# Attention gates of four batches fetched from DRAM, the feed-forward gate multiplied into the shared down weights, two-tensor forms in the normalisations, and a new call order

## The edit

The attention gates of batches 4 to 7 are read from DRAM instead of being spread by PE. The gate `gb` is multiplied into the shared down weights by GpSimd, once for each batch, and VectorE's product behind the down matmuls goes. The normalisations and their `+ EPS` become `scalar_tensor_tensor`. The lists of all four engines are reordered, with three of the four `rest(2)` gone. The number of `busy` matmuls stays 15.

```diff
-    gate_rows = nc.dram_tensor("gate_rows", (2, B, D), F32).ap()
+    gate_rows = nc.dram_tensor("gate_rows", (3, B, D), F32).ap()
...
@@ block.sync
-            sp.dma_start(gate_rows.rearrange("h b d -> b h d"), grow[0:B, D:3 * D]...
+            sp.dma_start(gate_rows.rearrange("h b d -> b h d"), grow[0:B, :]...
             sp.wait_ge(grow_out, 16)
+            sp.dma_start(ga_all[:, SPREAD:B, :].rearrange("p b d -> p (b d)"),
+                         gate_rows[0, SPREAD:B].rearrange("b d -> (b d)").partition_broadcast(P)).then_inc(ga_in, 16)
             for h, (whole, landed) in enumerate(((gb_all, gb_all_in), (gabo, gabo_in))):
...
@@ block.gpsimd
-                pool.wait_ge(ga_ready, 1 + b // 4)
+                if b < SPREAD:
+                    pool.wait_ge(ga_ready, 1)
+                else:
+                    pool.wait_ge(ga_in, 16)
                 nc.gpsimd.tensor_tensor(wv[:, b, 0:D], ga_all[:, b, :], wvo[:], ALU.mult)
...
+            def shared_weights(b):
+                if b == 0:
+                    pool.wait_ge(shared_in, 32)
+                    pool.wait_ge(gb_all_in, 16)
+                if b >= 2:
+                    pool.wait_ge(shdown_done, b - 1)
+                nc.gpsimd.tensor_tensor(wdg[b % 2][:], wdn[:, SHD:].rearrange("p (f d) -> p f d", f=FB),
+                                        gb_all[:, b:b + 1, :].to_broadcast([P, FB, D]), ALU.mult).then_inc(wdg_ready, 1)
...
             weights(3)
-            weights(4)
-            weights(5)
             rstd1_of(2)
-            weights(6)
-            weights(7)
             first_bias()
             rstd1_of(4)
             residual(0)
             residual(1)
+            shared_weights(0)
             residual(2)
             residual(3)
+            weights(4)
+            rstd(0)
             residual(4)
...
             rows(4)
+            shared_weights(6)
+            shared_weights(7)
             rstd(7)
             rows(5)
...
@@ block.vector
-                    done = nc.vector.tensor_scalar(xn1[s][:, t * D:(t + 1) * D], x_all[:, g, :], mv1[:, g, 0:1],
-                                                   rstd1[:, g:g + 1], ALU.subtract, ALU.mult)
+                    done = nc.vector.scalar_tensor_tensor(
+                        out=xn1[s][:, t * D:(t + 1) * D], in0=x_all[:, g, :], scalar=mv1[:, g, 0:1],
+                        in1=rstd1[:, g:g + 1].to_broadcast([P, D]), op0=ALU.subtract, op1=ALU.mult)
...           # the same in norm2, var1 and var2
-            def gated(b):
-                ...
-                nc.vector.tensor_tensor(shg[s][:]..., bank[7][:, L:2 * L]..., gb_all[:, b:b + 1, :]..., ALU.mult)
             def base_of(b):
-                dve.wait_ge(shg_ready, b + 1)
-                nc.vector.tensor_tensor(pay[:, ..., BASE:BASE + D], x1[...], shg[b % 2][:]..., ALU.add)
+                dve.wait_ge(shdown_done, b + 1)
+                nc.vector.tensor_tensor(pay[:, ..., BASE:BASE + D], bank[7][:, L:2 * L]..., x1[...], ALU.add)
...
-            norm1(2)
-            norm1(3)
             var1(4)
+            norm1(2)
+            masked(0)
+            norm1(3)
...
@@ block.tensor
             merge()
+            modulation(0)
             t1(0)
-            modulation(0)
             busy(2)
-            spread(0)
-            busy(1)
+            spread()                # 4 matmuls instead of 8 in two calls
             modulation(1)
-            spread(1)
+            busy(3)
             project(0)
             t1(1)
             scores(0)
             busy(2)
             project(1)
+            t1(2)
             attend(0)
+            t1(3)
             scores(1)
-            t1(2)
-            busy(2)
             project(2)
...
@@ def down
                 pe.wait_ge(shact_ready, b + 1)
+                pe.wait_ge(wdg_ready, b + 1)
-                                                wdn[:, SHD + f * D:SHD + (f + 1) * D], start=(f == 0), stop=(f == FB - 1))
+                                                wdg[s][:, f, :], start=(f == 0), stop=(f == FB - 1))
...
             rest(2)
             turned(0, h2_read=8)
-            rest(2)
             gate_up(0)
             turned(1)
-            rest(2)
+            down_out(0)
             turned(2)
             gate_up(1)
-            down_out(0)
             turned(3)
...
-            turned(5)
-            rest(2)
             turned(6)
+            gate_up(5)
             down_out(4)
-            gate_up(5)
```

More of the change, by code:

```diff
@@ L34 @@
 RING = 4
+SPREAD = 4
 EPS = 1e-5
@@ L186, in adaln_block @@
         acts = [sb(f"acts{s}", [P, FB * L]) for s in range(2)]
-        shg = [sb(f"shg{s}", [P, L]) for s in range(2)]
+        wdg = [sb(f"wdg{s}", [P, FB, D]) for s in range(2)]
         win = sb("win", [P, NV, ROW])
@@ L428, in _ @@
             residual(1)
+            shared_weights(0)
             residual(2)
             residual(3)
+            weights(4)
+            rstd(0)
             residual(4)
-            rstd(0)
             rstd1_of(6)
+            residual(5)
             rstd(1)
-            residual(5)
+            weights(5)
+            weights(6)
+            residual(6)
+            weights(7)
+            residual(7)
             rstd(2)
-            residual(6)
-            residual(7)
+            shared_weights(1)
             rstd(3)
+            shared_weights(2)
             rstd(4)
             rows(0)
+            shared_weights(3)
+            shared_weights(4)
             rows(1)
@@ L496, in merge_out, with ga_out @@
                 nc.scalar.copy(wvo[:], bank[3][:, D:2 * D]).then_inc(merge_ready, 1)
[L498 to L501, removed]
+            def ga_out():
+                act.wait_ge(spread_done, 1)
+                nc.scalar.copy(ga_all[:, 0:SPREAD, :].rearrange("p b d -> p (b d)"), bank[5][:]).then_inc(ga_ready, 1)
             def h_out(b):
@@ L613, in silu_out @@
                     nc.scalar.activation(sge[v % 2][:, P:F], bank[4][:, P:F], ACT.Silu).then_inc(silu_e_ready, 1)
+            bias_out()
             merge_out()
-            bias_out()
             h_out(0)
-            ga_out(0)
-            ga_out(1)
+            ga_out()
             q_out(0)
@@ L626, in _ @@
             gate_out(1)
+            h_out(2)
             gate2_out(1)
             vo_out(1)
-            h_out(2)
+            h_out(3)
             q_out(2)
             gate_out(2)
-            h_out(3)
             gate2_out(2)
@@ L647, in _ @@
             h2_out(1)
-            score_out(0)
-            score2_out(0)
-            xs_out(0)
             shared_silu(1)
             h2_out(2)
+            q_out(5)
+            score_out(0)
+            gate_out(5)
+            score2_out(0)
+            gate2_out(5)
+            xs_out(0)
+            vo_out(5)
+            shared_silu(2)
+            h2_out(3)
             score_out(1)
-            q_out(5)
             score2_out(1)
-            gate_out(5)
             xs_out(1)
[L658 to L661, removed]
             shared_silu(3)
+            h2_out(4)
             score_out(2)
@@ L665, in _ @@
             xs_out(2)
-            h2_out(4)
             h_out(6)
+            shared_silu(4)
             score_out(3)
+            h_out(7)
             score2_out(3)
-            shared_silu(4)
+            xs_out(3)
             q_out(6)
-            xs_out(3)
             gate_out(6)
@@ L675, in _ @@
             vo_out(6)
-            h_out(7)
+            score_out(4)
+            score2_out(4)
+            xs_out(4)
             q_out(7)
-            score_out(4)
             gate_out(7)
-            score2_out(4)
+            h2_out(5)
             gate2_out(7)
-            xs_out(4)
-            h2_out(5)
             vo_out(7)
-            shared_silu(5)
             score_out(5)
             score2_out(5)
+            xs_out(5)
+            shared_silu(5)
             h2_out(6)
-            xs_out(5)
-            shared_silu(6)
-            h2_out(7)
             score_out(6)
             score2_out(6)
+            shared_silu(6)
             xs_out(6)
+            h2_out(7)
+            weights_out(0)
+            score_out(7)
             shared_silu(7)
-            weights_out(0)
+            score2_out(7)
             weights_out(1)
+            xs_out(7)
             weights_out(2)
             weights_out(3)
-            score_out(7)
-            score2_out(7)
-            xs_out(7)
             xt_out(0)
@@ L712, in _ @@
             weights_out(6)
+            silu_out(3)
             xt_out(4)
-            silu_out(3)
             weights_out(7)
             silu_out(4)
+            xt_out(5)
             weights_out(8)
-            xt_out(5)
             xt_out(6)
             silu_out(5)
+            weights_out(9)
             xt_out(7)
-            weights_out(9)
             silu_out(6)
+            xt_out(8)
             weights_out(10)
-            xt_out(8)
-            xt_out(9)
             silu_out(7)
             weights_out(11)
+            xt_out(9)
```

(272 more changed lines are left out.)

64 lines of the change are left out of this document (29 added, 35 removed).

## The computation

```python
mod = (silu(c) @ wmod).reshape(8, 6, 1, 128)
sa, ca, ga, sb, cb, gb = (mod[:, k] for k in range(6))
ga, gb = (2 * (g >= 0) - 1) * maximum(abs(g), 0.25)      # for g in ga, gb
h = layernorm(x) * (1 + ca) + sa
x = x + ga * attention(h)       # q, k, v, a gate by row, state decayed by row, @ Wo + bo
h = layernorm(x) * (1 + cb) + sb
top = argmax(h @ gate_w.T); score = sigmoid(max(h @ gate_w.T))
x = x + gb * (swiglu_shared(h) + swiglu_expert[top](h * score))
```

## Where the time went without the edit

| | |
|---|---|
| median of 3 runs (lowest, highest) | 110.44 us (110.24, 110.72) |
| the profiled execution, its own time and its span | 110.39 us, 108.7 us |
| PE busy | 97.6 us, 90% |
| VectorE (DVE) busy | 78.9 us, 73% |
| GpSimd (POOL) busy | 63.3 us, 58% |
| ScalarE (ACT) busy | 60.8 us, 56% |
| mean granted TensorE clock | 0.985 |

### Profiler output for the unedited kernel

One profiled execution on the slowest core, in us unless ns is written; L12 is line 12 of the kernel. 1 busy time (PEld: TensorE's weight loads), 2 busy tenths in 40 slices (PEclk: granted clock), 3 DMA queues, 4 the chain that ended last, 5 costly groups with the idle time before them and its releaser, 6 DMA issues.

```text
span 108.7 us, 2700 instructions
## 1 busy us (share of the span) xinstructions
PE 97.6 (90%) x721; PEld 89.9 (83%) x721; DVE 78.9 (73%) x353; ACT 60.8 (56%) x175; POOL 63.3 (58%) x104
## 2 busy tenths in 40 slices
PE   5999897899999999999899898999999999999500
PEld 5789796799999999999787886989899999999300
DVE  1399999999997777789889799663566566666700
ACT  0434776576649277765525855663777667763100
POOL 7937979496227354672385075356346676666750
PEclk9999999999999999999999999999999999999995
DMA  2895769999970312312032388068899401110000
GB/s 56 214 317 168 207 252 282 363 327 368 395 329 3 145 59 95 145 73 79 0 145 112 91 260 314 31 174 242 244 356 333 168 30 36 31 48 25 27 1 0
DMA packets 12022, 17.78 MB, mean 164 GB/s; under 512 B 1545, under 2 KB 10268, under 8 KB 11752
## 3 DMA queue, kind: packets, MB, share of 16 engines
q1 hardware_dynamic: 9880, 13.20, 37.6%
q0 software_dynamic: 1760, 4.21, 10.6%
q10 hardware_dynamic: 368, 0.20, 1.0%
HBM read 10.77 MB, written 6.25 MB: 157 GB/s over the span
## 4 chain that ended last, share of the span: by engine, by line
PE 63%; POOL 12%; DVE 11%; issue 4%; SPq 3%; DMA 2%; POOLq 1%; ACT 1%; DVEq 0%
PE bank L1560 15%; PE bank L1586 9%; PE bank L1531 7%; PE bank L1510 7%; PE bank L1518 6%; POOL wvog L361 3%; SPq L283 3%; PE bank L1474 3%; PE bank L1546 2%; POOL rstd L349 2%; DMA win<-table 2%; PE bank L1422 2%; PE bank L1435 2%; PE bank L1417 2%; PE bank L1448 2%
## 5 line engine op out<-in xcount | busy, mean ns | idle before, releaser
L1560 PE MATMUL bank<-xt,w_now 128*128 128x128 f32 x184 | 24.7, 277 | 0.2 <-ACT xt L602 0.2
L392 POOL DMA_INDIRECT table<-pay,pos x16 | 16.0, 1002 | 13.3 <-DVE pos L946 9.6
L409 POOL DMA_INDIRECT out<-yg,number x18 | 17.6, 978 | 10.4 <-issue 7.1
L1560 PEld LDWEIGHTS bank<-xt,w_now 128*128 128x128 f32 x184 | 22.3, 191 | 0.3 <-issue 0.3
L1061 DVE TENSOR_TENSOR acte<-bank,sge 128x256 f32<-128x256 f32 x22 | 9.3, 424 | 11.8 <-PE bank L1586 9.1
L1586 PE MATMUL bank<-wdn,acte 128*128 x92 | 14.7, 282 | 0.5 <-DVE again L1051 0.4
L609 ACT ACTIVATE sge<-bank 128x256 f32<-128x256 f32 x22 | 8.5, 384 | 11.7 <-PE bank L1560 11.7
L593 ACT COPY w_now<-wgu 128x512 f32 x23 | 13.8, 613 | 1.0 <-issue 1.0
L1586 PEld LDWEIGHTS bank<-wdn,acte 128*128 128x128 f32 x92 | 12.2, 191 | 1.4 <-issue 1.0
L388 POOL TENSOR_TENSOR rstd<-ve,mhalf 128x2 f32<-128x2 f32 x8 | 5.9, 732 | 7.6 <-DVE ve L894 7.6
L1531 PE MATMUL bank<-wdn,acts 128*128 128x128 f32 x64 | 8.8, 281 | 0.9 <-DVE acts L954 0.5
(11 more groups left out here) (176 smaller groups left out, 230.8 us busy)
## 6 DMA issues: line engine op xcount, KB each, us to landing
win<-table SPq DMA_DIRECT2D x23, 192.5 KB, 4.0
wgu<-w_gu SPq DMA_DIRECT2D x1, 2048.0 KB, 14.2
table<-fill SPq DMA_DIRECT2D x1, 1540.0 KB, 9.8
pay<-gb_all SPq DMA_DIRECT2D x2, 512.0 KB, 4.3
wdn<-w_down SPq DMA_DIRECT2D x1, 1024.0 KB, 15.0
x_all<-x SPq DMA_DIRECT2D x3, 256.0 KB, 5.1
gb_all<-gate_rows SPq DMA_DIRECT2D x1, 512.0 KB, 3.9
gabo<-gate_rows SPq DMA_DIRECT2D x1, 512.0 KB, 4.7
```

The lines of the kernel that those rows point to most:

```text
L392: nc.gpsimd.indirect_dma_start(table, bass.IndirectOffsetOnAxis(pos[:, t:t + 1], 0), pay[:, t, lo:hi], None, element_offset=lo).then_inc(s ...
L409: nc.gpsimd.indirect_dma_start(out_rows, bass.IndirectOffsetOnAxis(at, 0), yg[:, v, :], None, bounds_check=NT * P - 1, oob_is_err=False).t ...
L1560: done = nc.tensor.matmul(to[:, n * P:(n + 1) * P], w_now[k][:, n * P:(n + 1) * P], xt[:, k * P:(k + 1) * P], start=True, stop=True)
```

## On the chip

Run time went up by 1.0%.

The kernel after takes 111.94 us (median of 11 runs), the kernel before, run beside it, 110.72 us. The ratio is 1.0102, with a 95% interval of 1.0074 to 1.0130: slower by 1.0%, where 107.9 us had been forecast. Times are medians of all runs, but ratios leave out the executions that fell in a slower state of the chip, so a ratio can differ from the quotient of its two medians. The profiled execution took 111.71 us, its span is 109.9 us (before: 110.39 and 108.7).

A forecast was written before the change was run, and what follows sets the result against it. PE was taken as the busiest engine, without gap from 25 to 40 us, so time is won only ahead, behind batch 7 and in PE's waits. 1.4 + 0.8 + 0.45 = 2.65 us, from 110.44 to 107.8, taken as 107.9 us (106.5 to 109.6).

The forecast's parts named there:

- The start: 1.4 us: Ahead of PE's full stretch (25 to 40 us): PE's idle, about 1.0 us, and removed filler and spread together gain 1.4 us.
- the 2.9 us that the new forms were to give VectorE: 16 normalisations at about 290 ns instead of 473 were to give VectorE 2.9 us.
- The two-tensor form takes about 290 ns: VectorE's normalisations: the new form takes about 290 ns instead of 473, no longer held up by GpSimd.
- Three VectorE products less between 50 and 60 us: Three removed products of 422 ns, there and just behind, partly beside waits for the activations: counted as 0.8 us.
- The call lists count nothing: No term for the new order; 25 to 50 us counted nothing, PE's work being the same; other fillers nothing.
- The filler of 0.45 us at the late windows: In front of the first late window's matmuls, on the chain; its removal counts in full, 0.45 us.
- The strongest way to the other side: GpSimd's new products delay roots or scatters 0.4 us per batch, costing 3.2 us: 111.0 us; slower by over 0.5%: 0.08.

## Review

### Why the prediction was wrong

The kernel was forecast to go from 110.44 to 107.9 us and went 1.0% the other way, to 111.94 us beside 110.72. The main cause: two parts of the change that the sum counted as a gain or as nothing, GpSimd's products with the shared down weights and the new call lists, each cost at least about as much as the one part that helps, the gates by way of DRAM, brings. Put alone into the kernel before, the DRAM gates took it to 109.52 us (ratio 0.9888) and the products took it to 112.22 us (1.0128). The new lists, with the DRAM gates and without the products, took it to 111.21 us (1.0051), so they cost 1.6% over the old lists. Going on from there, the two-tensor forms add 0.1% (1.0065) and the products 0.4% (1.0102); neither step is clear of its intervals. Going the other way, all new operations with the old lists are at 1.0168, and the new lists then cost nothing. The costs don't add, as they delay the same event: the turn (transpose) of the second late window on PE, behind which each kernel of the table takes 34.6 to 35.4 us more. In the table `t2` is the second normalisation's transpose on PE, the root is GpSimd's reciprocal root (`rstd`), and a load is a window's read from the table in DRAM.

| starts, us, in each one's profile | first `t2` | root of batch 7 | second `gate_up` | first late load | second late window on PE | span |
|---|---|---|---|---|---|---|
| before | 24.09 | 55.42 | 66.15 | 70.44 | 73.79 | 108.7 |
| after | 22.86 | 55.98 | 67.76 | 70.63 | 75.30 | 109.9 |
| DRAM gates alone | 23.03 | 54.42 | 65.13 | 69.40 | 72.71 | 107.3 |
| products alone | 24.32 | 57.20 | 67.68 | 71.56 | 75.93 | 110.7 |
| DRAM gates and new lists | 22.50 | 55.04 | 66.98 | 69.97 | 74.28 | 109.7 |
| all new operations, old lists | 23.69 | 57.17 | 67.66 | 71.56 | 75.32 | 109.9 |

Not all of the 1.5 us by which the kernel after is late at this event comes from work put in the wrong place. The load of the second late window is issued 0.19 us later than before (71.45 against 71.26 us) but takes 3.72 us where before it took at most 2.53, and PE stands 0.97 us for it. Why it takes longer is not shown.

Step by step:

- *The start: 1.4 us, since VectorE and GpSimd are relieved ahead of the stretch where PE is full.* Right in direction and nearly in size at that place, but partly by luck: the first second-normalisation transpose comes 1.23 us earlier (22.86 against 24.09), and the 2.9 us that the new forms were to give VectorE are no part of it. With the DRAM gates alone, without the new forms, it comes 1.06 us earlier (23.03) and the microsecond is kept to the end; the chain of waits there has 1.70 us of GpSimd's gate products instead of 3.4 us. With the DRAM gates and the new lists, again without the new forms, it comes at 22.50 us. In the kernel after it was handed back between 24 and 38 us: PE waits 0.6 us for batch 1's second normalisation, which now stands in VectorE's list behind the first normalisations of batches 6 and 7, and the stretch of 25 to 40 us has 0.84 us of idle in place of none.
- *The two-tensor form takes about 290 ns, as GpSimd no longer holds it up.* This step failed. The form took 459 and 438 ns on the mean, where the old one took 473 and 379. It is stretched in the same way when a GpSimd instruction with tensor inputs runs beside it. The timeline after, both engines:

```profile
24.66 0.77 POOL L390 TENSOR_TENSOR x_all<-x_all,gabo 128x256 f32<-128x256 f32 x1
24.77 1.27 DVE L878 SCALAR_TENSOR_TENSOR xn<-x,mv,rstd 128x128 f32<-128x128 f32 x2
25.40 0.50 POOL L368 TENSOR_TENSOR wvog<-ga_all,wvo 128x128 f32<-128x128 f32 x1
...
27.48 0.73 POOL L399 TENSOR_TENSOR wdg<-wdn,gb_all 128x256 f32<-128x256 f32 x1
28.27 0.58 DVE L878 SCALAR_TENSOR_TENSOR xn<-x,mv,rstd 128x128 f32<-128x128 f32 x2
```

  The pair takes 1.27 us beside GpSimd and 0.58 us, 290 ns each, once GpSimd is done. The old form does the same, as two lines of the kernel before show, the first beside GpSimd's residual products and the second with GpSimd at rest:

```profile
19.10 1.17 DVE L843 TENSOR_SCALAR xn<-x_all,mv,rstd 128x128 f32<-128x128 f32 x2
...
27.48 0.59 DVE L843 TENSOR_SCALAR xn<-x_all,mv,rstd 128x128 f32<-128x128 f32 x2
```

  My 290 ns is the undisturbed duration of both forms; the 473 ns that I set it against is a mean with holds in it. Put back in the kernel after, the old form took it to 111.34 us (ratio 1.0079), which the intervals don't tell from 1.0102. The Trainium skill, SBUF — State Buffer, section "SBUF: two separate sides", says that a VectorE instruction with two SBUF inputs and a GpSimd one that reads SBUF exclude each other for a whole instruction; the new form's 1.27 us beside GpSimd agrees. By that sentence the new form escapes nothing, as it has two tensor inputs where the old one had one.
- *Three VectorE products less between 50 and 60 us, where PE and VectorE release each other: 0.8 us.* Failed, and it is the step that the products decide. The windows' busy times, on which it rested, say nothing of what releases what. Of the eight products only the last is on the chain of waits of the kernel before, at 62.60 us with 0.42 us, so 0.8 us was too much even for VectorE alone. What VectorE lost, GpSimd got, 742 ns instead of 422 each, in a list where they stand ahead of roots and scatters. With the products alone batch 7's root starts at 57.20 instead of 55.42 us. With the last two put behind that root half of the cost came back (111.34 us, ratio 1.0069) and the other half showed as a later first window load, 62.20 instead of 60.80 us, since the scatters then stood behind them.
- *The call lists count nothing,* beyond the start and the fillers. Failed: 1.6% without the products. The last shared down matmuls now stand behind the last rank (the matmuls that place the last batch's rows among their expert's); with the DRAM gates in both, PE is through with them at 62.59 instead of 61.55 us. The first `down_out` stands ahead of the second `gate_up`, and with the DRAM gates and new lists PE waits 1.33 us (in the kernel after 1.01) for VectorE's activation product, which stands behind most of the arithmetic of the late windows' addresses. With the window stage alone put back into the old order the kernel after took 111.6 us, hardly less: PE then came to the late windows in time and stood 1.02 us for the second one's load.
- *The filler of 0.45 us at the late windows counts in full.* Failed: it stood between the transposes of the first and the second of them, and in its place PE waits 0.97 us for the second late window's load. That load took 3.72 us from issue to landing, where in the kernel before it landed within 2.53 us (issued at 71.26, used at 73.79).
- *The strongest way to the other side: 0.4 us in each batch, 111.0 us.* The right mechanism, given 8% with all that is slower, and at the wrong place: not a little in each batch (with the products alone PE is 0.3 us late at 50 us), but 1.8 us in one, where GpSimd has two products between a scatter and a root.

What stays open: why the second late load took 3.7 us in the kernel after (3.4 with the products alone and with the DRAM gates and new lists, 2.7 with the products behind the root); how the DRAM gates' microsecond is lost under the old lists once the products are in, as no run has the two under those lists without the two-tensor forms; and how much of the 1.0% belongs to the products and how much to the lists in the kernel as it stands, because the answer depends on which is taken out first. The DRAM gates' number rests on three runs, and its interval is wide (0.9808 to 0.9969).

### What to carry to other kernels

Work moved from a busy engine to an idle one is not priced by the idle share but by what stands behind it in that engine's list: look for the root, the scatter or the load that has to be issued after it, and at the batch where the chain goes through it. When a change brings several parts and a new call order, find the one event behind which PE has no gap, and ask of each part whether it moves that event; parts that delay the same event are not to be added, and neither are their repairs. And a mean taken from a group holds the waits of that group: before a new form is priced with the undisturbed duration of another, see what the long ones ran beside, and whether the new form is exempt.

### What the runs showed of the hardware

With GpSimd's products taken out of the kernel after, the granted clock fell in the profiled execution. PE had been busy 3.52 of 4 us and then 2.22 of 4. With the one-tensor forms as well it was busy 3.07 and 2.67 us in the same two stretches, the same sum, and the clock stayed at 1.00. The windows of the first of these runs (length; busy us of PE, its weight loads, VectorE, ScalarE, GpSimd; granted clock, DMA share, GB/s):

```profile
60.00:64.00 4.00, 3.52 (x31) 3.25 (x29) 3.12 (x16) 2.86 (x9) 0.37 (x1) 1.00 0.52 149
64.00:68.00 4.00, 2.22 (x15) 1.87 (x14) 3.45 (x17) 1.32 (x4) 3.09 (x4) 0.92 0.73 253
68.00:72.00 4.00, 4.00 (x26) 4.00 (x25) 1.06 (x5) 1.84 (x6) 1.37 (x2) 0.65 0.31 93
...
69.00:70.00 1.00, 1.00 (x7) 1.00 (x7) 0.00 (x0) 0.00 (x0) 0.30 (x1) 0.50 0.54 181
```

Between 69 and 70 us the granted clock was 0.50, the lower of its two levels (1.2 GHz). Eight matmuls of an early window took 1.91 us there and 1.06 us at full clock. The median of 111.3 us does not come from it: the three of the ten executions with a mean granted clock of 0.961 to 0.963 took 111.02 to 111.74 us, the other seven, at 0.978 to 0.989, 110.86 to 112.09 us.

VectorE's small bf16 comparison (`hots`, two tensor inputs) took 247 ns on the mean in the kernel after, one of the eight 0.78 us, and 172 ns with GpSimd's products taken out; the f32 product of two tensors behind the windows took 292 ns before and after, beside GpSimd's scatters. A GpSimd root of 2 values for each partition takes 718 ns (732 ns in the kernel before), as long as a product of 256 columns (742 ns).
